# Graph attention on one core: the order of gather, weigh and sum over the units, and the pace of the scans

**Trace summary.** One profiled execution on the slowest core, in us unless ns is written; L12 is line 12 of the kernel. 1 busy time (PEld: TensorE's weight loads), 2 busy tenths in 40 slices (PEclk: granted clock), 3 DMA queues, 4 the chain that ended last, 5 costly groups with the idle time before them and its releaser, 6 DMA issues.

```text
span 871.4 us, 10106 instructions
## 1 busy us (share of the span) xinstructions
PE 614.9 (71%) x2587; PEld 459.6 (53%) x2626; DVE 504.7 (58%) x2337; ACT 533.8 (61%) x545; POOL 416.8 (48%) x453
## 2 busy tenths in 40 slices
PE   2637667676358677787787787878777874998665
PEld 2424444444036555666555565655565653776554
DVE  3447867766536365656645674664566563854563
ACT  2658878898856566665656566575666656535500
POOL 6323343431067555654565655445655544545440
PEclk9877987988557788777887777877877776867767
DMA  9999999999999999999999999999999999977421
GB/s 349 427 426 426 426 426 426 425 425 427 426 416 409 411 416 414 412 413 413 401 403 413 403 402 402 389 405 398 394 404 408 404 408 380 364 310 263 144 53 36
DMA packets 61164, 328.89 MB, mean 377 GB/s; under 512 B 10935, under 2 KB 11925, under 8 KB 27312
## 3 DMA queue, kind: packets, MB, share of 16 engines
q1 hardware_dynamic: 38016, 276.84, 77.3%
q0 software_dynamic: 17920, 42.46, 13.5%
q10 hardware_dynamic: 5168, 8.92, 2.8%
HBM read 319.62 MB, written 16.84 MB: 386 GB/s over the span
## 4 chain that ended last, share of the span: by engine, by line
DMA 58%; issue 15%; PE 12%; ACT 5%; DVE 5%; SPq 2%; POOL 2%; DVEq 1%; ACTq 0%; POOLq 0%
DMA adj_sb<-in_adj_dram 53%; PE pT L575 5%; DMA table<-arena 4%; ACT mask L431 4%; PE packed L532 2%; PE pT L582 2%; SPq L295 1%; PE pz L565 1%; POOL rstd L344 1%; PE pz L548 1%; PE pz L557 1%; ACT arena L446 1%; POOL arena L353 1%; DVE vals L704 1%; DVE arena L693 1%
## 5 line engine op out<-in xcount | busy, mean ns | idle before, releaser
L431 ACT ACTIVATE mask<-adj_sb 128x4096 uint8<-128x4096 int32 x128 | 463.2, 3619 | 240.2 <-DMA adj_sb<-in_adj_dram 233.8
L406 POOL DMA_INDIRECT arena<-table,idx x320 | 333.2, 1041 | 280.0 <-DVE idx L753 112.1
L575 PE MATMUL pT<-arena,wts 128*128 128x256 f32 x512 | 189.6, 550 | 0.3 <-DVE wts L805 0.3
L532 PE MATMUL packed<-mask,shifts 128*128 128x512 f16 x512 | 143.8, 412 | 39.7 <-ACT mask L431 37.1
L575 PEld LDWEIGHTS pT<-arena,wts 128*128 128x128 f32 x512 | 146.6, 294 | 32.4 <-issue 0.4
L565 PE MATMUL pz<-wexp,band 128*128 128x12 f32 x256 | 58.0, 361 | 100.4 <-ACT wexp L453 100.4
L805 DVE TENSOR_TENSOR wts<-ident,wexp 128x1024 f32<-128x1024 f32 x32 | 39.3, 1229 | 131.3 <-ACT wexp L453 131.2
L565 PEld LDWEIGHTS pz<-wexp,band 128*128 128x128 f32 x256 | 55.0, 317 | 103.0 <-ACT wexp L453 103.0
L516 PE MATMUL pz<-arena 128*128 128x256 f32 x256 | 76.4, 451 | 29.9 <-DVE arena L679 20.3
L532 PEld LDWEIGHTS packed<-mask,shifts 128*128 128x128 bf16 x512 | 51.6, 106 | 84.4 <-ACT mask L431 28.7
L516 PEld LDWEIGHTS pz<-arena 128*128 128x128 f32 x256 | 55.3, 228 | 42.7 <-DVE arena L679 24.0
(11 more groups left out here) (99 smaller groups left out, 716.0 us busy)
## 6 DMA issues: line engine op xcount, KB each, us to landing
adj_sb<-in_adj_dram SPq DMA_DIRECT2D x256, 1024.0 KB, 15.6
table<-arena POOLq DMA_DIRECT2D x32, 258.0 KB, 6.4
xres<-in_x_dram SPq DMA_DIRECT2D x8, 1024.0 KB, 24.3
out_dram<-ot ACTq DMA_DIRECT2D x32, 256.0 KB, 8.3
arena<-table,idx POOLq DMA_INDIRECT x320, 6.3
arena<-in_L_gnn_W_dram ACTq DMA_DIRECT2D x1, 256.0 KB, 8.2
arena<-in_L_gnn_b_dram ACTq DMA_DIRECT2D x1, 128.0 KB, 11.3
arena<-in_L_gnn_a_dram ACTq DMA_DIRECT2D x1, 128.0 KB, 14.4
```

Of the source, the lines that this page charges most:

```text
L406: pool.indirect_dma_start(out=slots[:, u % 3, s, :], out_offset=None, in_=table[:, :], in_offset=bass.IndirectOffsetOnAxis(ap=idx[:, u % 2 ...
L431: nc.scalar.activation(mask[:, f % MRING, :].rearrange("p (c o) -> p o c", o=2), adj_sb[:, f % RING, :].rearrange("p (o c) -> p o c", o=2) ...
L532: last = nc.tensor.matmul(packed[k % RING][:, :], shifts[:, NJ * i + j, :], words[:, j * BW:(j + 1) * BW], start=False, stop=(i == 1 and j ...
L575: nc.tensor.matmul(acc[u % 2][:, t, :], diag[:, t, s, :], slots[:, u % 3, t * L + s, 0:D], start=(t == 0 and s == 0), stop=False)
```

**Old kernel.**

| what | value |
|---|---|
| median of 3 runs | 873.67 us (873.55 to 874.8) |
| profiled execution, its span | 873.15 us, 871.4 us |
| TensorE matmul busy | 614.9 us (71%) |
| VectorE busy | 504.7 us (58%) |
| ScalarE busy | 533.8 us (61%), of it 463.2 in 128 scans |
| GpSimd busy | 416.8 us (48%) |
| moved by DMA | 328.89 MB |
| the chain that ended last | 58% DMA, 15% issue, 12% TensorE matmul |

**Reference program.**

```python
h = jnp.maximum(_layernorm(x, axis=-1), 0.0)      # x: 8192 x 256, f32
inp = h @ W                                       # W: 256 x 256
e = (jnp.tanh(inp + b) @ a)[:, 0]                 # one score for each node
mask = adj > 0                                    # adj: 8192 x 8192, int32, about 4 ones in a row
scores = jnp.where(mask, e[None, :], -1e30)
w = jnp.where(mask, jnp.exp(scores - scores.max(axis=1, keepdims=True)), 0.0)
out = x + (w / jnp.maximum(w.sum(axis=1, keepdims=True), 1e-30)) @ inp
```

**Change tried.** In every step n from 0 to 33, unit n is gathered, unit n - 1 is weighed and unit n - 2 is summed; there is no step with two units and no change of lag, and there is one step more at the end. The scans of the 88 halves left after the first stage are spread evenly over the steps up to n = 30; before, they ran a little faster up to n = 25 and then slowed. Four mask buffers stand in place of three, two of `band` and `whose` in place of three, and `ramp16` shrinks to a quarter and is read by broadcast. In a step TensorE now sums first and packs around `weights_out`; VectorE finds at the start of a step until near the end. The functions called are those of the kernel before, the buffers' numbers apart. Core of the diff:

```diff
-    MRING = 3
+    MRING = 4
-    CLOSE = NU - 4
-    LAST_HALVES = {NU - 6: NH - 10, NU - 5: NH - 8, NU - 4: NH - 6, NU - 3: NH - 3}
+    CLOSER, CLOSE = S_UNIT + NU - 9, S_UNIT + NU - 5
...
-        if n < NU - 6:
-            return EARLY + (NH - 12 - EARLY) * n // (NU - 7)
-        return LAST_HALVES.get(n, NH)
+        return min(NH, EARLY + (NH - EARLY) * (s - S_UNIT) // (NU - 2))
...
     def packed_by(s):
-        return halves(s) if s >= S_UNIT + CLOSE else halves(s - 1)
+        return halves(s if s >= CLOSE else s - 1)
     def found_by(s):
-        return (packed_by(s) if s >= S_UNIT + CLOSE else packed_by(s - 1)) // 2
+        return packed_by(s if s >= CLOSER else s - 1) // 2
...
-        band = sb("band", [P, 3, 2, PG * P], f32)
-        whose = sb("whose", [P, 3, PG, 2], f32)
+        band = sb("band", [P, 2, 2, PG * P], f32)
+        whose = sb("whose", [P, 2, PG, 2], f32)
...
 # ScalarE
             for n in range(NU + 1):
-                todo = list(scans(S_UNIT + n))
-                for c in sums(n):
-                    weigh(c)
-                    for f in todo[:1]:
-                        scan(f)
-                    del todo[:1]
-                    if c:
-                        store(c - 1)
-                for f in todo:
+                for f in scans(S_UNIT + n)[:1]:
+                    scan(f)
+                if n >= 1:
+                    weigh(n - 1)
+                if n >= 2:
+                    store(n - 2)
+                for f in scans(S_UNIT + n)[1:]:
                     scan(f)
...
 # TensorE
-            for n in range(NU + 1):
+            for n in range(NU + 2):
                 s = S_UNIT + n
-                ready = ready_packs(s)
+                if n < NU:
+                    prefix(n)
...
-                if n > CLOSE:
-                    if n < NU:
-                        prefix(n)
-                    for c in sums(n):
-                        scores_back(c)
-                else:
-                    for c in sums(n)[:1]:
-                        scores_back(c)
-                    prefix(n)
-                for f in ready:
-                    pack(f)
+                if n >= 2:
+                    sum_rows(n - 2)
+                    sum_places(n - 2)
                 if n < NU:
                     look_up(n)
-                for c in sums(n):
-                    if c != sums(n)[0]:
-                        scores_back(c)
-                    weights_out(c)
-                    sum_rows(c)
-                    sum_places(c)
-                for f in packs(s)[len(ready):]:
+                if 1 <= n <= NU:
+                    scores_back(n - 1)
+                for f in packs(s)[:1]:
+                    pack(f)
+                if 1 <= n <= NU:
+                    weights_out(n - 1)
+                for f in packs(s)[1:]:
                     pack(f)
...
 # VectorE
-            for n in range(NU + 1):
-                if CLOSE < n < NU:
+            for n in range(NU + 2):
+                s = S_UNIT + n
+                if n < NU:
                     row_slots(n)
+                if s < CLOSER:
+                    for k in finds(s):
+                        find(k)
                 if n == NU:
                     losses()
                     flags()
-                for c in sums(n)[:1]:
-                    place_scores(c)
-                if n <= CLOSE:
-                    row_slots(n)
-                for c in sums(n)[:1]:
-                    if c:
-                        finish(c - 1)
-                    row_max(c)
                 if n < NU:
                     places(n)
-                for c in sums(n)[:1]:
-                    diagonals(c)
+                    if n >= 1:
+                        place_scores(n - 1)
+                if n >= 2:
+                    finish(n - 2)
+                if n == NU:
+                    place_scores(n - 1)
                 if n < NU:
                     place_slots(n)
-                for c in sums(n)[:1]:
-                    place_weights(c)
-                for c in sums(n)[1:]:
-                    place_scores(c)
-                    finish(c - 1)
-                    row_max(c)
-                    diagonals(c)
-                    place_weights(c)
-                for k in finds(S_UNIT + n):
-                    find(k)
-            finish(NU - 1)
+                if 1 <= n <= NU:
+                    row_max(n - 1)
+                    diagonals(n - 1)
+                    place_weights(n - 1)
+                if s >= CLOSER:
+                    for k in finds(s):
+                        find(k)
```

More of the change, by code:

```diff
@@ L64, in gnn_layer @@
     EARLY = 40
-    CLOSE = NU - 4
-    LAST_HALVES = {NU - 6: NH - 10, NU - 5: NH - 8, NU - 4: NH - 6, NU - 3: NH - 3}
+    CLOSER, CLOSE = S_UNIT + NU - 9, S_UNIT + NU - 5
     def halves(s):
-        n = s - S_UNIT
         if s < 2:
             return 0
-        if n <= 0:
+        if s <= S_UNIT:
             return EARLY * (s - 1) // (S_UNIT - 1)
-        if n < NU - 6:
-            return EARLY + (NH - 12 - EARLY) * n // (NU - 7)
-        return LAST_HALVES.get(n, NH)
+        return min(NH, EARLY + (NH - EARLY) * (s - S_UNIT) // (NU - 2))
     def packed_by(s):
-        return halves(s) if s >= S_UNIT + CLOSE else halves(s - 1)
+        return halves(s if s >= CLOSE else s - 1)
     def found_by(s):
-        return (packed_by(s) if s >= S_UNIT + CLOSE else packed_by(s - 1)) // 2
+        return packed_by(s if s >= CLOSER else s - 1) // 2
     def scans(s):
@@ L89, in packs @@
         return range(packed_by(s - 1), packed_by(s))
-    def ready_packs(s):
-        return [f for f in packs(s) if f < halves(s - 1)][:2]
     def finds(s):
         return range(found_by(s - 1), found_by(s))
[L98 to L102, removed]
     def block_at(r):
@@ L130, in gnn_layer @@
         unit16 = sb("unit16", [P, P], bf16)
-        ramp16 = sb("ramp16", [P, BW], bf16)
+        ramp16 = sb("ramp16", [P, CW], bf16)
         ones = sb("ones", [P, P], f32)
@@ L365, in constants @@
                 nc.gpsimd.memset(ones[:, :], 1.0).then_inc(gconst, 1)
-                nc.gpsimd.iota(ramp16[:, :].rearrange("p (c w) -> p c w", w=CW), pattern=[[0, NCH], [1, CW]], base=0,
+                nc.gpsimd.iota(ramp16[:, :], pattern=[[1, CW]], base=0,
                                channel_multiplier=0, allow_small_or_imprecise_dtypes=True).then_inc(consts, 1)
@@ L528, in pack @@
                         pe.wait_ge(searched, k - RING + 1)
-                    nc.tensor.matmul(packed[k % RING][:, :], unit16[:, :], ramp16[:, :], start=True, stop=False)
+                    nc.tensor.matmul(packed[k % RING][:, :].rearrange("p (c w) -> p c w", w=CW), unit16[:, :],
+                                     ramp16[:, :].unsqueeze(1).broadcast_to([P, NCH, CW]), start=True, stop=False)
                 words = mask[:, f % MRING, :].bitcast(f16)
@@ L547, in look_up @@
                     for t in range(2):
-                        last = nc.tensor.matmul(found_at[:, g, :], band[:, u % 3, t, g * P:(g + 1) * P],
+                        last = nc.tensor.matmul(found_at[:, g, :], band[:, u % 2, t, g * P:(g + 1) * P],
                                                 lists[:, 2 * u + t, L:], start=(t == 0), stop=(t == 1))
@@ L564, in weights_out @@
                     for t in range(2):
-                        last = nc.tensor.matmul(w_at[:, g, :], band[:, u % 3, t, g * P:(g + 1) * P], wexp[:, t, L:],
+                        last = nc.tensor.matmul(w_at[:, g, :], band[:, u % 2, t, g * P:(g + 1) * P], wexp[:, t, L:],
                                                 start=(t == 0), stop=(t == 1))
@@ L761, in places @@
                 for t in range(2):
-                    v.tensor_scalar(band[:, u % 3, t, :], number[:, :], lists[:, 2 * u + t, K:K + 1], None, op0=ALU.is_gt)
+                    v.tensor_scalar(band[:, u % 2, t, :], number[:, :], lists[:, 2 * u + t, K:K + 1], None, op0=ALU.is_gt)
                 v.drain()
                 for t in range(2):
-                    last = v.scalar_tensor_tensor(band[:, u % 3, t, :], in0=number[:, :], scalar=ends[:, t:t + 1],
-                                                  in1=band[:, u % 3, t, :], op0=ALU.is_le, op1=ALU.mult)
+                    last = v.scalar_tensor_tensor(band[:, u % 2, t, :], in0=number[:, :], scalar=ends[:, t:t + 1],
+                                                  in1=band[:, u % 2, t, :], op0=ALU.is_le, op1=ALU.mult)
                 last.then_inc(band_ready, 1)
@@ L770, in place_slots @@
                 dve.wait_ge(found_at_ready, u + 1)
-                v.tensor_copy(whose[:, u % 3, :, :], found_at[:, :, OV:OV + 2])
+                v.tensor_copy(whose[:, u % 2, :, :], found_at[:, :, OV:OV + 2])
                 v.drain()
                 for g in range(PG):
-                    v.scalar_tensor_tensor(junk[:, g, :], in0=nth[:, g, :], scalar=whose[:, u % 3, g, 0:1],
```

(9 more changed lines are left out.)

**Forecast.** The prediction took DMA as the bound until about 740 us, then units run in series. Steps 28 to 30 from about 730 to 805 us, then 20, 17 and 13 us, gave about 855 us of span; predicted time 857 us, range 842 to 872.

**Effect.** Slower: a run takes 1.2% more time than it did.

The changed kernel takes 884.33 us (884.03 to 885.6), beside it the kernel before 874.23 us: a ratio of 1.0117, 95% interval 1.0096 to 1.0139. It is slower by about 10 us. The profiled execution took 884.51 us, its span is 882.8 us (871.4 before).

The account below looks back on a forecast made before the run.

Parts of the forecast that it names:

- Where DMA bounds the kernel: Until about 740 us DMA queues are full at about 400 GB/s; the change moves the same bytes and gains nothing there.
- steps 28 to 30 at 25 us each from about 730 us, to 805: Closing steps without the double step: packs and finds in series with the weights, 25 us a step, ending at 805 us.
- The end: Behind step 30: 20 us for the last gather, 17 for its weights, 13 for its own sums and the store.
- the bytes that were left, 25.5 MB: Last seven slices: 64 us at 400 GB/s, in at about 783 us with the output, some 30 us earlier than before.
- The other side: Waits add 5 us to TensorE's 15.2; some 30 steps lose about 1 us each, ending near 885 us; slower: chance 0.17.

**Why the prediction was wrong.**

The prediction was 857 us, faster, with a range of 842 to 872 us; measured were 884.33 us, 1.0117 (1.0096 to 1.0139) of the kernel before.

**The main cause.** In the new order the weights of a unit stand behind the sums of the unit before it, and all but the first scan of a step stand behind the weights. In step 30 ScalarE waits 12.39 us for the row maximum that `weigh` needs, with two scans behind it whose data are there. In the kernel before the scans stood behind the weights too, and ScalarE waited 12.07 us, but `weigh` started 3.2 us behind the step's `row_slots`, ahead of the sums, and the last scans ran beside them. After the change it starts 12.7 us behind it, sums and scans run one after the other, and step 30 takes 27.5 us for 22.9. With all scans of steps 28 to 31 put ahead of `weigh`, and nothing else changed, the kernel took 873.54 us, 0.9984 (0.9967 to 1.0) of the kernel before: that one edit is worth the whole loss. Of the 9.0 us that it won in steps 28 to 30, 2.3 are shorter sums: TensorE's granted clock was 0.73 there, 0.65 in the changed kernel and 0.76 in the kernel before. No run separates that share from the rest.

**What stood beside it.** That edit does not show that the loss arose in these steps alone. Set against the kernel before, the changed kernel is 8.6 us late at step 24, loses 3.1 us in steps 24 to 30 without step 28, wins 7.9 us in step 28, where the double step was (21.6 us for 29.5), and loses 7.5 us behind the last `row_slots` (42.6 us for 35.1). So what the double step gave back is nearly what the end took: three sums stand there and not two. With most of the third left out that stretch took 38.2 us and the kernel 880.01 us. The 8.6 us are there when step 23 is over, where three finds are moved behind the weights at once and the step takes 30.8 us; with one of the three moved back that step took 28.1 us and the kernel 881.68 us. How much of the 8.6 us is this switch and how much the new pace of the scans is not shown. These two times are 4.3 and 2.7 us below the changed kernel's, with intervals that overlap its own, so each is weaker evidence than the scans. From step 24 on the kernel waits for itself and hardly for DMA: up to the last `row_slots` its scans wait 2.8 us in all for adjacency data, those of the kernel before 26.5 us, and the last wait for the adjacency on its chain of waits ends at 666 us, in the kernel before at 731.

**Where DMA bounds the kernel: right.** The prediction held that nothing can be gained where the DMA queues are full. From 300 to 640 us the changed kernel moves 404 GB/s with the queues full, the kernel before 406. `row_slots` of unit 23 comes at 653.79 us for 661.15, but that is no lead: by its plan two halves fewer are scanned by the end of that step (107 for 109).

**The step that failed: "steps 28 to 30 at 25 us each from about 730 us, to 805".** The size of a step was near: they took 21.6, 23.8 and 27.5 us. The start was wrong, and the prediction named no row for it. Step 28 of the kernel before began at 760.7 us by its `row_slots`, not at 730; its chain of waits shows a sum at 737 us behind the last long DMA wait, and I took it for the first of the double step, though it was that of unit 24 in step 26. In the changed kernel step 28 began at 767.2 us. 37 us are in that one term. The end, given 50 us for the last gather, weights and sums, took 42.6 us. With the terms as measured the sum is 767 + 73 + 43 = 883 us of span (882.8); with the start alone put right, and 75 and 50 us left as predicted, it is 892 us, so the two other terms were a little too long.

**Why the start could not move earlier.** The prediction divided the bytes that were left, 25.5 MB, by 400 GB/s and had them in at about 783 us, some 30 us earlier than before. That sum has a slip: 25.5 MB are the bytes of the last six slices, from 741 us on, and 783 us counts their 64 us from the start of the last seven, 719 us. The last seven hold 33.8 MB, or 84 us, which gives 803 us and takes two thirds of those 30 us away. And a half is loaded only when a buffer of the ring is scanned, and behind step 23 the scans go by the steps: the last scan of the changed kernel began at 829.65 us, 5.3 us later than before. Spare DMA time there was an effect of the serial steps. It can be drawn on only by an order that scans earlier: with the scans of the closing steps ahead of the weights the last one began at 807.61 us.

**The other side, as the prediction named it: right in time by luck, wrong in place.** It had the kernel end near 885 us if waits stretch each of some 30 steps beyond the 19.2 us that DMA needs. The time was hit, but steps 18 to 22 took 18.5 us each on average, and the time was lost at the switch of step 23 and behind it. A kernel with the look-up in front of the sums in all steps shows the thing that was feared: TensorE waited 90.0 us for the band between 300 and 640 us, DMA fell to 369 GB/s, and it took 937.34 us. The new order, sums first, avoids just that in the long stretch.

**The pace of the scans does not explain the loss.** With the old pace in the new order the kernel took 897.39 us, 13 us more. With the even pace and the new rule of packs and finds in the old order it took 878.53 us, 1.0065 (1.0042 to 1.0087), which is about half of the changed kernel's loss. So the pace helps in the one order and may cost in the other; pace and rule were not tried apart, nor were the four mask buffers and the two of `band` and `whose` tried alone.

The Trainium skill, page "TensorE: Matmul & The Clock Gate", section "Architectural detail: the array is 16× 32×32, not 1× 128×128", says that the queues of ScalarE and VectorE are strictly first in, first out. The trace agrees: two scans that wait for nothing else stand behind `weigh` through its wait of 12.39 us, and they move up only when the program puts them ahead of it.

**What to carry to other kernels.**

An order of work that is right while DMA sets the pace can be wrong where the work runs out: in the long stretch "sums first" hides the finds, in the last steps it holds up the scans that feed the next step. For the closing steps, write down for each engine what it waits for and what stands behind that wait, and put work whose data are there (here the scans) ahead of a wait that comes late. And before bytes are divided by the full rate, place each step of the closing stretch on the trace by an instruction that opens it, and not by one that several steps have in common.

**What the runs showed of the hardware.**

I had not expected that leaving a sum out would slow what stands behind it. TensorE had been idle for 5.13 us ahead of step 31's first matmuls, and its granted clock was 0.50, that is 1.2 GHz. In the changed kernel the sum of unit 29 then runs without a gap, and the clock rises within it; the look-up and the scores behind it find it at 1.00, 2.4 GHz. By windows (us, busy times, granted clock, DMA share, GB/s):

```profile
841.00:845.00 4.00, 4.00 (x11) 3.28 (x12) 2.19 (x9) 0.00 (x0) 3.08 (x4) 0.50 0.23 63
845.00:849.40 4.40, 4.40 (x17) 3.68 (x16) 0.00 (x0) 0.00 (x0) 3.49 (x4) 0.74 0.35 91
849.40:851.40 2.00, 1.95 (x18) 1.83 (x16) 1.55 (x9) 0.00 (x0) 1.10 (x2) 1.00 0.21 63
```

With 20 of the 24 matmuls left out the clock stays at 0.50 through the look-up and the scores of that step:

```profile
843.40:845.40 2.00, 1.94 (x10) 1.92 (x10) 1.36 (x6) 0.00 (x0) 1.70 (x2) 0.50 0.37 96
845.40:848.00 2.60, 1.67 (x8) 1.56 (x8) 2.03 (x13) 0.15 (x1) 1.99 (x3) 0.50 0.27 68
```

The look-up takes 0.96 us at the one level and 1.89 us at the other. The Trainium skill, page "TensorE: Matmul & The Clock Gate", section "What's actually happening", says that the throttled state is the default and that activity releases it; these rows agree.
